# Second feed-forward's ternary weights, bias rows and first norms prepared inside the second cross attention

### What is the reference?

```python
def _L1_ffn_ref(x, w1, b1, w2, b2):          # w1 is 2048 x 512, w2 is 512 x 2048
    EPS = 1e-05
    def _act_quant(x):
        scale = 127.0 / jnp.clip(jnp.max(jnp.abs(x), axis=-1, keepdims=True), EPS, None)
        return jnp.clip(jnp.round(x * scale), -128.0, 127.0) / scale
    def _weight_quant(w):
        scale = 1.0 / jnp.clip(jnp.mean(jnp.abs(w)), EPS, None)
        return jnp.clip(jnp.round(w * scale), -1.0, 1.0) / scale
    def _bitlinear(x, w, b):
        return jnp.einsum('bsd,hd->bsh', _act_quant(x), _weight_quant(w)) + b
    h = jax.nn.gelu(_bitlinear(x, w1, b1), approximate=False)
    return _bitlinear(h, w2, b2)
...
x = x + jnp.tanh(g_xattn[1]) * _L1_xattn_ref(_layernorm(x, axis=-1), ctx_1024, ...)
x = x + jnp.tanh(g_ffn[1]) * _L1_ffn_ref(_layernorm(x, axis=-1), L1_ffn_w1, L1_ffn_b1, L1_ffn_w2, L1_ffn_b2)
```

### What was edited?

The magnitudes of both weights are summed in chunks by ScalarE during the first 32 units of the attention (8 instructions over 128 x 2048). Their totals go through DRAM to all partitions, and VectorE makes the two means at unit 42. From unit 48 on, once in 8 units, GpSimd scales a chunk and adds the rounding constant, and ScalarE writes the sign of the result less that constant as bf16, which is the clipped ternary weight; the weights are read from DRAM a second time for this. Bias rows are split into their two parts on GpSimd in turn 7. The statistics of the first four token tiles are taken in the last turn, and their first two norms after it. The first weight is still transposed after the attention, the second one between the first hidden tiles. The loop over turns is unrolled on VectorE, ScalarE, GpSimd and the transfer queue; TensorE keeps its loop.

```diff
             def back_sync(sp):
-                with sp.Fori(0, NG - 1) as j:
+                sp.wait_ge(s_pj, PJ0 + KVO + NT)
+                for j in range(NG - 1):
                     for b in range(B):
+                        ffn["loads"](sp, B * j + b)
...
+                for h in range(B * (NG - 1), TURNS):
+                    ffn["loads"](sp, h)
...
             OUT_AT = LAG + 2
+            MEAN_AT = 42
...
+            def every_turn(engine, body):
+
+                for h in range(TURNS):
+                    body(h // B, h % B, "first" if h == 0 else "last" if h == TURNS - 1 else "")
                 body(NG, 0, "after")
...
                         w = n % RING
+                        if own and h * NU + n == MEAN_AT:
+                            ffn["means"](dve)
+                        if part == "last" and n == NU - 4:
+                            ffn["statistics"](dve, 0)
+                        if part == "after" and n == 4:
+                            ffn["first norms"](dve)
                         if own:
                             dve.wait_ge(s_sc, SC0 + NU * h + n + 1)
                             dve.tensor_reduce(most[:, w, 0:1], SC[n % 2][:, 0:MAIN], AX.X, ALU.max, negate=True)
...
 
-                turns(dve, body)
+                every_turn(dve, body)
 
...
+                        if own:
+                            ffn["magnitudes"](act, h * NU + n)
+                            ffn["ternary"](act, h * NU + n)
+                        if part == "after" and n == LAG:
+                            ffn["root"](act, 0)
                         if before and n == OUT_AT - 1:
                             outputs(1, PAIR * h)
                         if own and n == OUT_AT - 1 + NU // 2:
                             outputs(0, PAIR * h + 1)
 
-                turns(act, body)
+                every_turn(act, body)
 
...
-                turns(pool, body)
+                        ffn["weights"](pool, h * NU + n)
+
+                every_turn(pool, body)
 
...
+
+        x2_done, half_done = cross_attention_1()
         phase.close()
         phase = ExitStack()
...
+            def load(sp, i):
+                n = (HC // CH) if i < CH else 1
+                sp.dma_start(ring[i % 2][:, :].rearrange("p (t d) -> p t d", t=n), source(i)).then_inc(s_w[i % 2], 16)
+
+            def loads(sp, turn):
+
+                if turn == 0:
+                    load(sp, 0)
+                    load(sp, 1)
+                    for i in range(2, 5):
+                        sp.wait_ge(s_red, i - 1)
+                        load(sp, i)
+                elif turn == 1:
+                    for i in range(5, CHUNKS):
+                        sp.wait_ge(s_red, i - 1)
+                        load(sp, i)
+                elif turn == 2:
+                    sp.wait_ge(s_red, CHUNKS)
+                    for w in range(2):
+                        sp.dma_start(sizes[w], size[:, w, :]).then_inc(s_sum, 16)
+                    load(sp, 1)
+                    sp.wait_ge(s_sum, 32)
+                    sp.dma_start(ring[0][:, 0:2 * P * CH], sizes.rearrange("w p k -> (w p k)").partition_broadcast(P)).then_inc(s_sum, 16)
+                    sp.wait_ge(s_mean, 2)
+                    load(sp, 0)
+                elif turn < 7:
+                    for i in {3: (2, 3), 4: (4,), 5: (5, 6), 6: (7,)}[turn]:
+                        sp.wait_ge(s_wq, i - 1)
+                        load(sp, i)
+                else:
+                    sp.wait_ge(s_wq, CHUNKS - 1)
+                    sp.dma_start(braw[:, :], a["L1_ffn_b1"].partition_broadcast(2)).then_inc(s_b, 16)
+                    sp.wait_ge(s_wr, CHUNKS + 2)
+                    sp.dma_start(brows[2:4, :].bitcast(F32), blow[:, :].bitcast(F32)).then_inc(s_b, 16)
+
+            def means(dve):
+
+                dve.wait_ge(s_sum, 48)
+                for w in range(2):
+                    dve.tensor_reduce(total[:, w:w + 1], ring[0][:, w * P * CH:(w + 1) * P * CH], AX.X, ALU.add).then_inc(s_mean, 1)
+                dve.wait_ge(s_mean, 2)
+                dve.tensor_scalar(wmean[:, :], total[:, :], 1.0 / (HID * D), LEAST, ALU.mult, ALU.max).then_inc(s_mean, 1)
+                dve.wait_ge(s_mean, 3)
+                dve.reciprocal(winv[:, :], wmean[:, :]).then_inc(s_mean, 1)
+
+            def magnitudes(act, slot):
+                if slot == 40:
+                    act.activation(unmagic[:, 0:1], ident[:, 0:1], ACT.Copy, scale=0.0, bias=-MAGIC)
+
+                if slot < SIZED + 4 * CHUNKS and slot % 4 == 3:
+                    i = (slot - SIZED) // 4
+                    act.wait_ge(s_w[i % 2], 16 * (i // 2 + 1))
+                    act.activation(ring[i % 2][:, :], ring[i % 2][:, :], ACT.Abs,
+                                   accum_out=size[:, i // CH, i % CH:i % CH + 1]).then_inc(s_red, 1)
+
+            def ternary(act, slot):
+
+                if ROUNDED <= slot - AFTER < ROUNDED + 8 * CHUNKS and (slot - AFTER) % 8 == 1:
+                    i = (slot - AFTER - ROUNDED) // 8
+                    w, k = i // CH, i % CH
+                    dst = wq1[:, k * HC // CH:(k + 1) * HC // CH, :].rearrange("p t d -> p (t d)") if w == 0 else (
+                        wq2[:, k, :] if k < CH - 1 else wq2_last[:, :])
+                    act.wait_ge(s_wr, i + 1)
+                    act.activation(dst, ring[i % 2][:, :], ACT.Sign, bias=unmagic[:, 0:1]).then_inc(s_wq, 1)
+
+            def weights(pool, slot):
+
+                if ROUNDED <= slot < ROUNDED + 8 * CHUNKS:
+                    i, part = (slot - ROUNDED) // 8, slot % 8
+                    w, r = i // CH, ring[i % 2][:, :]
+                    if part == 1:
+                        pool.wait_ge(s_w[i % 2], 16 * (CH + i // 2 + 1))
+                        pool.wait_ge(s_mean, 4)
+                        pool.tensor_scalar(r, r, winv[:, w:w + 1], MAGIC, ALU.mult, ALU.add).then_inc(s_wr, 1)
+                elif slot == ROUNDED + 8 * CHUNKS + 1:
+                    pool.wait_ge(s_b, 16)
+                    pool.tensor_copy(brows[0:2, :], braw[:, :]).then_inc(s_wr, 1)
+                elif slot == ROUNDED + 8 * CHUNKS + 3:
+                    pool.wait_ge(s_wr, CHUNKS + 1)
+                    pool.tensor_tensor(blow[:, :], braw[:, :], brows[0:2, :].bitcast(F32), ALU.subtract).then_inc(s_wr, 1)
+                elif slot == ROUNDED + 8 * CHUNKS + 5:
+                    pool.tensor_copy(identb[:, :], ident[:, :]).then_inc(s_wr, 1)
+
+            def half_statistics(dve, k):
+                tiles = range(k * QT, (k + 1) * QT)
+                dve.wait_ge(*(half_done, x2_done)[k])
+                for t in tiles:
+                    dve.bn_stats(stats[:, 6 * t:6 * t + 6], x3[:, t, :]).then_inc(s_stat, 1)
+                for t in tiles:
+                    dve.wait_ge(s_stat, 3 * NT + t + 1)
+                    dve.bn_aggr(mv[:, 2 * t:2 * t + 2], stats[:, 6 * t:6 * t + 6]).then_inc(s_mv, 1)
+
+            def half_root(act, k):
+                act.wait_ge(s_mv, 3 * NT + (k + 1) * QT)
+                act.activation(std[:, k * QT:(k + 1) * QT], mv[:, :].rearrange("p (t k) -> p t k", k=2)[:, k * QT:(k + 1) * QT, 1], ACT.Sqrt,
+                               bias=eps[:, 0:1]).then_inc(s_std, 1)
+
+            def half_inverse(dve, k):
+                dve.wait_ge(s_std, 4 + k + 1)
+                dve.reciprocal(rstd[:, k * QT:(k + 1) * QT], std[:, k * QT:(k + 1) * QT]).then_inc(s_rstd, 1)
+                dve.wait_ge(s_rstd, 4 + k + 1)
+
+            ffn["loads"], ffn["means"], ffn["weights"] = loads, means, weights
+            ffn["magnitudes"], ffn["ternary"] = magnitudes, ternary
...
+            def norm(dve, t):
+                s = t % 2
+                if t >= 2:
+                    dve.wait_ge(s_qh, t - 1)
+                    dve.wait_ge(s_th, t - 1)
+                step(dve, dve.tensor_scalar(h[s][:, :], x3[:, t, :], mv[:, 2 * t:2 * t + 1], rstd[:, t:t + 1], ALU.subtract, ALU.mult))
+                q = scales(dve, h[s][:, :], t, 0)
+                twice = q.to_broadcast([P, 2])
+                step(dve, dve.tensor_scalar(u[s][:, 0:4:2], twice, winv[:, 0:1], None, ALU.mult))
+                step(dve, dve.scalar_tensor_tensor(u[s][:, 1:4:2], twice, winv[:, 0:1], u[s][:, 0:4:2].bitcast(F32), ALU.mult, ALU.subtract))
+                dve.tensor_scalar(h[s][:, :], h[s][:, :], q, MAGIC, ALU.mult, ALU.add).then_inc(s_rh, 1)
+
+            def first_norms(dve):
+                half_inverse(dve, 0)
+                for t in range(2):
+                    norm(dve, t)
+
+            ffn["first norms"] = first_norms
+
...
             def vector(dve):
-                dve.wait_ge(*x2_done)
-                dve.memset(ones[:, :], 1.0).then_inc(s_mean, 1)
-                dve.wait_ge(s_sum, 1)
-                dve.tensor_scalar(wmean[:, :], HID_B[0][:, 0:2], 1.0 / (HID * D), LEAST, ALU.mult, ALU.max).then_inc(s_mean, 1)
-                dve.wait_ge(s_mean, 2)
```

(166 more changed lines are left out.)

25 lines of the change are left out of this document (4 added, 21 removed).

### What did one profiled run look like?

How to read it: one execution, slowest core, us unless ns; L and a number is a source line. 1 busy time by engine, 2 the same in 40 slices (tenths; PEclk the granted TensorE clock), 3 DMA queues, 4 the chain that set the end, 5 groups by cost and what they waited for, 6 DMA issues and landing times.

```text
span 2796.7 us, 46182 instructions
## 1 busy us (share of the span) xinstructions
PE 2393.9 (86%) x14830; PEld 1987.3 (71%) x14830; DVE 1716.2 (61%) x3849; ACT 1483.7 (53%) x3054; POOL 1096.9 (39%) x1553
## 2 busy tenths in 40 slices
PE   5999999999985899898988575999995688989558
PEld 3778878787774788888887354999994576767434
DVE  2555555555554666666666663555665587878576
ACT  3444444444443666666665353444442686767565
POOL 0322232322230444444444265777772654444200
PEclk9999999999997899999999696999997899999879
DMA  3000000000001000000000455666765432233100
GB/s 114 20 12 13 14 19 11 7 19 11 7 1 41 20 1 19 19 19 19 19 19 1 151 175 188 189 191 196 198 171 119 121 86 71 56 70 97 65 1 31
DMA packets 140157, 181.51 MB, mean 65 GB/s; under 512 B 20564, under 2 KB 84308, under 8 KB 139412
## 3 DMA queue, kind: packets, MB, share of 16 engines
q1 hardware_dynamic: 127912, 152.28, 18.3%
q0 software_dynamic: 10992, 25.96, 4.3%
q10 hardware_dynamic: 1152, 2.10, 0.3%
HBM read 138.35 MB, written 41.94 MB: 64 GB/s over the span
## 4 chain that ended last, share of the span: by engine, by line
PE 69%; DVE 11%; ACT 7%; issue 7%; DMA 3%; POOL 3%; DVEq 0%; SPq 0%; ACTq 0%; POOLq 0%
PE pair L2153 8%; PE pair L537 7%; PE pair L1081 5%; PE pair L565 4%; PE pair L1131 4%; PE pair L2627 4%; PE pair L498 4%; PE pair L523 3%; PE pair L2171 3%; PE pair L1153 3%; PE pair L2610 3%; PE pair L2639 2%; PE pair L1115 2%; PE pair L554 2%; PE pair L504 2%
## 5 line engine op out<-in xcount | busy, mean ns | idle before, releaser
L435 ACT ACTIVATE x_p<-x_p,x_least 128x1024 f32<-128x1024 f32 x128 | 147.3, 1151 | 307.3 <-DVE x_least L391 307.3
L469 POOL TENSOR_TENSOR x_carry<-x_rtotal 128x1 f32<-128x1 f32 x128 | 24.7, 193 | 559.7 <-DVE x_rtotal L368 559.7
L375 DVE TENSOR_TENSOR x_pT<-pair,x_pT 128x512 fp32r<-128x512 f32 x256 | 164.3, 683 | 122.2 <-ACT x_pT L454 122.2
L2153 PE MATMUL pair<-m_h,e_w 128*128 128x320 f32 x1536 | 230.2, 310 | 1.1 <-DVE m_h L2068 1.1
L2153 PEld LDWEIGHTS pair<-m_h,e_w 128*128 128x128 f32 x1536 | 228.7, 189 | 2.7 <-issue 1.5
L537 PE MATMUL pair<-x_pT,x_v 128*128 128x256 f32 x1536 | 209.4, 293 | 9.2 <-DVE x_pT L375 9.2
L537 PEld LDWEIGHTS pair<-x_pT,x_v 128*128 128x128 f32 x1536 | 193.8, 194 | 26.3 <-issue 18.4
L993 ACT ACTIVATE s_p<-s_p,s_least 128x128 f32<-128x128 f32 (+3 forms) x256 | 143.6, 561 | 123.1 <-DVE s_least L903 123.1
L565 PE MATMUL pair<-x_kT,x_qT 128*128 128x512 f32 x768 | 206.9, 404 | 0.0
L2539 DVE TENSOR_REDUCE z_most<-pair 128x1 f32<-128x1008 f32 x128 | 153.9, 1203 | 84.0 <-PE pair L2649 51.7
L1131 PE MATMUL pair<-s_pT,s_v 128*128 128x256 f32 (+1 forms) x1152 | 158.3, 284 | 47.1 <-DVE s_pT L880 47.1
(11 more groups left out here) (345 smaller groups left out, 6105.6 us busy)
## 6 DMA issues: line engine op xcount, KB each, us to landing
e_raw<-in_L_ffn_w SPq DMA_DIRECT2D x48, 1024.0 KB
z_kS<-z_k SPq DMA_DIRECT2D x24, 512.0 KB, 9.8
z_v<-z_vst SPq DMA_DIRECT2D x16, 512.0 KB, 3.0
f_raw<-in_L_ffn_w SPq DMA_DIRECT2D x2, 4096.0 KB, 13.4
z_vS<-z_v SPq DMA_DIRECT2D x8, 960.0 KB, 5.5
z_qS<-z_q SPq DMA_DIRECT2D x24, 256.0 KB, 4.4
s_wraw<-in_L_ffn_wq SPq DMA_DIRECT2D x9, 512.0 KB, 4.5
x_wq<-in_L_xattn_Wq SPq DMA_DIRECT2D x8, 512.0 KB, 3.5
```

Source lines behind the costliest of these rows:

```text
L375: dve.tensor_tensor(pT[1][:, keys, q * P:(q + 1) * P], TR[j][:, :].rearrange("p (k n) -> p k n", n=P), pT[0][:, keys, q * P:(q + 1) * P].b ...
L435: act.activation(p[n][:, :], p[n][:, :], ACT.Exp, scale=-1.0, bias=least[:, n:n + 1], accum_out=total[:, n:n + 1]).then_inc(s_ex, 1)
L2153: mm = pe.matmul(GU[m % 2][:, j * BANK:j * BANK + CAP], w[x0][:, c, m * P:(m + 1) * P], XS[s][x1][:, c, :], start=(n == 0 and c == 0), sto ...
```

### What were the times without the change?

| | before |
|---|---|
| time, median of 3 runs | 2804.84 us (2801.63 to 2804.94) |
| profiled execution | 2798.46 us, span 2796.7 us |
| PE busy | 2393.9 us, 86% of the span |
| DVE busy | 1716.2 us, 61% |
| ACT busy | 1483.7 us, 53% |
| POOL busy | 1096.9 us, 39% |
| granted TensorE clock, mean | 0.944 |
| 2500 to 2560 us (attention) | PE 54.30, DVE 51.79, ACT 48.11, POOL 29.57 us busy of 60 |
| 2640 to 2660 us (feed-forward's start) | PE 0.59, DVE 2.81, ACT 10.64, POOL 0.00 us busy of 20, clock 0.50 |
| 2680 to 2796 us (token tiles) | PE 97.98, DVE 72.68, ACT 65.03 us busy of 116, clock 0.90 |

### Did it help?

About level: a run takes 0.32% less time than it did.

The changed kernel takes 2793.95 us (median of 14 runs, 2785.44 to 2801.62), the kernel before in the same comparisons 2802.85 us (14 runs, 2799.18 to 2805.37): a ratio of 0.9968, 95% interval 0.9957 to 0.998. It is 9 us faster, where 37 were forecast. The profiled execution took 2791.96 us, span 2789.8 us.

What follows compares the result with a forecast made beforehand. Between attention and first hidden tile a weight-preparation chain was taken to bound the kernel; VectorE, TensorE and ScalarE were about nine tenths busy in attention. 2804.84 - 44 - 20 + 22 + 5 = 2768 us, range 2750 to 2786.

Steps and rivals of the forecast that it cites:

- The feed-forward's start: Between attention's last output tile and first hidden matmul: the 60.4 us gap shrinks to 12 to 14 us; 44 us gained net.
- interleaving the second weight's transposes: Between the first hidden tiles of the feed-forward: transposes of the second weight placed there give back some 3 us.
- Unrolling: In the attention's loop over turns: removes two 8.2 us issue stretches where VectorE and ScalarE jump back; 20 us gained.
- The long turns: Attention turns with a jump back in the loop: read as 60.1 us, against 50.1 us without one.
- ScalarE's insertions: In the attention: 8 signs and 8 sums, about 31 us of work, of which 1.4 us each shows; 22 us lost.
- GpSimd's two chunks: In the attention: a GpSimd chunk of some 2.5 us should fit into its idle half, with no loss in the sum.
- VectorE's additions: Four statistics of 0.68 us, two means and part of two norms on VectorE; 5 us lost together.
- the claim behind both: In the attention: ScalarE's and VectorE's added work was priced at 22 and 5 us, with no term for waits on transfers.

### Why was the prediction wrong?

The prediction was 2768 us with a range of 2750 to 2786; the kernel took 2793.95. The main cause is that the attention waited three times for data that the transfer queue had issued late, about 27 us in all, and the prediction had no term for that. Its steps, one by one:

- **The feed-forward's start, 44 us gained by preparing weights and norms inside the attention: right.** From the last tile of `x` to the end the kernel before took 162.1 us and the changed one 116.5, 45.6 less. Inside it two sizes were off and cancelled: the first hidden matmul starts 8.3 us after the last tile and not 12 to 14, and interleaving the second weight's transposes gave back 6.5 us and not 3 (from the first hidden matmul to the first output matmul 27.7 us before, 34.2 after). That the sum came out is in part luck.
- **Unrolling, 20 us gained: right, and shown alone.** The kernel before with only its loop over turns unrolled on VectorE, ScalarE, GpSimd and the transfer queue took 2780.38 us, and its attention fell from 433.2 to 413.3 us. The two stretches of 8.2 us of issue stood at the loop's jumps and are gone without them. The long turns took 59.9 and 59.6 us, not the 60.1 us that the prediction read.
- **ScalarE's insertions, eight sums of magnitudes and eight signs, 22 us lost: right in mechanism, too large.** With the three waits gone and the eight sums cut to 64 columns, 5.6 us went from the attention's first two stretches. A turn with two signs takes 51.8 us instead of 50.0; GpSimd's two chunks, to which the prediction gave nothing, are in these 1.8 us, and no run separates them. That makes 5.6 + 4 x 1.8 = about 13 us. The sums and signs take 1.9 to 2.0 us each, and more than half of each is hidden. The prediction called ScalarE nine tenths busy; in the kernel before it was busy 48.11 of 60 us, eight tenths, and so had more idle time to cover them.
- **VectorE's additions, 5 us lost: too small.** The last turn, with four statistics in it, became 3.5 us longer (45.1 to 48.6 us), VectorE spends 1.6 us on the means, and the stretch behind the last turn, with two norms in it, became 3.6 us longer (11.3 to 14.9 us): about 9 us. Of the 3.6, 1.4 are a projection at TensorE's lower clock, 3.37 us instead of 1.98. No run took these additions out, so the split is read from the profiles and not shown by an experiment.
- **The step that failed is the claim behind both: that what the change adds to the attention is the busy time of its instructions.** The prediction took each inserted instruction's data as present. They were not: every engine runs its list in order, so an inserted instruction that waits for a transfer stops the attention behind it. With the sums of magnitudes begun four units later, the means made four units later and the last chunk loaded a turn earlier, and every instruction kept, the kernel took 2761.5 us, 32 less, and inside the forecast range. That it also came below 2768 fits with ScalarE's work, which cost less than forecast.

The measured outcome adds up like this: 65.5 us were gained as forecast (45.6 and 19.9), about 22 us were spent on the added work (13 and 9), and some 27 us on three waits for transfers. The stretches where they fall became shorter by 10.9, 12.0 and 4.0 us when the transfers were moved: the first from 71.0 to 60.1 us with all three moved, the others from 64.0 to 52.0 and from 56.6 to 52.6 us with one moved at a time. VectorE's three idle stretches are 9.2, 10.2 and 3.4 us; the rest of the 27 is what came behind them, part of it at TensorE's lower level: the granted clock was 0.50 (1.2 of 2.4 GHz) from 2223 to 2232 us, from 2356 to 2368 and from 2585 to 2587. 65.5 - 22 - 27 leaves 16.5 us for the two profiles from the attention's first reduction on VectorE on, which differ by 14.9 (595.3 and 580.4 us); the other 1.6 us stay open. Against the forecast, the waits are 27 us more, ScalarE's work 9 less, VectorE's 4 more and the gains 1.5 more: 20 of the 26 us that the forecast missed by. The rest stays open.

Why two of the transfers were late was in the diff. The queue's list has the weights' loads of a turn behind the waits of the turn before. The sums were ready at 2319.7 us and were sent at 2353.13, 33 us later, because the queue stood at the loads of values and then of the output weight for the next heads, each behind a wait, the last one for projections. The last chunk's buffer was free at 2527.1 us and its load went out at 2574.26, 47 us later, behind the same loads and those of queries and keys. The first chunk's load stood behind the loads for the attention's start, went out at 2218.52 us, when ScalarE was ready for it, and took 7.5 us to land. In the experiments two of the three waits went because the instructions that use the data came later; sending those transfers earlier was not tried. The means were asked for at unit 42, and two steps through DRAM took from 2353.13 to 2361.9 us, about three units. The prediction had priced every engine's list and never walked the transfer queue's.

In the profiles the changed kernel also began the attention 8 us later than the one before (2209.4 and 2201.4 us), in code that is alike; 14.9 - 8.0 = 6.9 us is the whole difference of the two spans. Of the 8 us, 2.6 are there at 71 us, and 4.6 come up between 776 and 1061 us; from 800 to 1000 us the granted TensorE clock was 0.82, and 0.85 in the kernel before. The code does not fix it: with the three transfers moved and the code ahead of the attention the same, that clock was 0.85 and the attention began at 2201.6 us. The changed kernel's times spread over 16 us, those of the kernel before over 6. How much of the 9 us measured is due to this stays open, and so does what makes that clock differ.

### What carries over to other kernels?

When work is moved into a busy stage, walk the transfer queue's list as well: for each inserted instruction that waits for a transfer, find the moment its source is ready, the waits that stand ahead of it in the queue, and the moment it lands, and place the instruction behind that. On in-order engines an instruction a few units too early costs its whole wait (12 us here for 4 units), while its own busy time is partly hidden. A hardware loop whose body is long is worth trying unrolled by itself before anything is built around it; here that alone gave 19 us.

### What did the runs show of the hardware?

**A jump back in the loop cost VectorE 8.3 us of issue and ScalarE 6.9 and 7.6 us, TensorE none visible.** The timeline of the kernel before has, behind its two jumps:

```profile
2350.27 1.09 ACT L2561 ACTIVATE z_pT<-pair 128x512 fp32r<-128x512 f32 x2 [6.92 <-issue]
2351.43 1.21 DVE L2539 TENSOR_REDUCE z_most<-pair 128x1 f32<-128x1008 f32 x1 [8.31 <-issue]
...
2461.12 1.09 ACT L2561 ACTIVATE z_pT<-pair 128x512 fp32r<-128x512 f32 x2 [7.64 <-issue]
2461.53 1.21 DVE L2539 TENSOR_REDUCE z_most<-pair 128x1 f32<-128x1008 f32 x1 [8.27 <-issue]
```

The turn with a jump took 59.6 to 59.9 us, without one 50.1, and with the loop unrolled on all but TensorE all six took 50.0 to 50.2. A jump thus cost more than its stall: TensorE's granted clock was 0.51 from 2348 to 2358 us, and 1.00 in the 10 us before. The Trainium skill, Runtime: NRT & Kernel Launch, section Instruction fetch mechanics, says that a taken branch to code outside the fetched window makes the engine wait for a fetch from memory, and that TensorE's instruction memory is larger than the others'. The stalls of VectorE and ScalarE agree with the first, though the trace shows only that nothing was issued and not why. TensorE's crossing without one fits the second, which no run here tests; what TensorE would show with a longer body was not tried.

**TensorE's clock fell to its lower level around idle stretches of 3 us and less.** Behind the attention VectorE makes two norms before it adds the first output tile, and TensorE idles 3.11 us. The four matmuls of a projection then take 3.8 us instead of 2.0. From the chain of waits of the kernel with all three transfers moved (start us, us, what):

```profile
2629.41 3.80 PE pair L2664 x4
2633.24 0.76 DVE x L2568
2634.04 3.80 PE pair L2664 x4
2637.86 0.76 DVE x L2568
2638.67 3.64 PE pair L2664 x4
```

and its busy time in stretches (from:to, us, then busy us and count of each engine, granted clock, transfers):

```profile
2366.00:2620.00 254.00, 224.25 (x1476) 179.80 (x1476) 209.65 (x410) 202.05 (x476) 136.67 (x240) 0.99 0.27 73
2629.40:2643.00 13.60, 11.19 (x12) 3.52 (x12) 2.17 (x3) 0.00 (x0) 0.00 (x0) 0.54 0.00 0
```

A mean of 0.54 is almost all 1.2 GHz, after 0.99, almost all 2.4 GHz, in the attention. In the changed kernel only one of these projections is slow, 3.37 us, in the other three 1.98 to 2.00; in the kernel before all are 1.98. So the last projection to the last tile takes 11.3 us before, 14.9 in one profile and 18.8 in another of kernels that are alike there. The clock falls at this place in all six profiles with the two norms and in neither of the two without. Inside the attention, too, single projections are slow: with the three transfers moved those at 2314.21 and 2419.75 us take 3.68 and 3.44 us, and the intervals that begin with them are the long ones, 53.7 and 53.5 us beside 51.8. TensorE had idled 1.48 us and then 0.33 us shortly before each of the two. Why the clock stays down longer in one profile than in another is open.

**The sign needed no table load of its own.** A table load is ScalarE's change to another set of functions. ScalarE's trace after the change has one load of 1.28 us at 2198.27 us, before the first exponential, and the next at 2654.72 for the square root, with eight signs and eight magnitudes between exponentials. The Trainium skill, ScalarE: Activation LUTs, section Table sets: the hidden batching unit, says that cheap functions such as the absolute value stand in every set; the trace agrees for the magnitudes, and shows the same for the sign.
